# Typed sum of the last layer: eight gathered groups ahead of the dense products, x split in pieces, 25 dense quads instead of 23

**Profiler page.** One profiled execution on the slowest core, in us unless ns is written; L12 is line 12 of the kernel. 1 busy time (PEld: TensorE's weight loads), 2 busy tenths in 40 slices (PEclk: granted clock), 3 DMA queues, 4 the chain that ended last, 5 costly groups with the idle time before them and its releaser, 6 DMA issues. The chain is left out here.

```text
span 3805.8 us, 50786 instructions
## 1 busy us (share of the span) xinstructions
PE 2080.9 (55%) x12274; PEld 1255.8 (33%) x12275; DVE 2466.1 (65%) x6963; ACT 1004.8 (26%) x1696; POOL 2026.7 (53%) x1912
## 2 busy tenths in 40 slices
PE   3988699954661000000000001888887588788877
PEld 1434355531211000000000000666665444444436
DVE  7999754337995677777767764887875554343433
ACT  4955594000110000000000100222221244444421
POOL 2000000002775777777777772777776277777760
PEclk9999899978995555555555555899898589999998
DMA  1100000033110111111111111221212122222211
GB/s 35 67 18 2 18 0 0 17 45 50 27 34 9 15 15 16 15 15 15 15 15 15 16 15 42 53 52 53 53 53 59 56 59 65 67 65 64 68 46 41
DMA packets 129552, 131.89 MB, mean 35 GB/s; under 512 B 58241, under 2 KB 104970, under 8 KB 129322
## 3 DMA queue, kind: packets, MB, share of 16 engines
q0 software_dynamic: 58944, 77.06, 9.6%
q1 hardware_dynamic: 69998, 52.37, 5.6%
q10 hardware_dynamic: 384, 0.00, 0.0%
HBM read 109.93 MB, written 19.37 MB: 34 GB/s over the span
## 5 line engine op out<-in xcount | busy, mean ns | idle before, releaser
L1370 POOL DMA_INDIRECT rows<-ranked_rows,where x800 | 868.2, 1085 | 267.1 <-issue 243.5
L1607 POOL DMA_INDIRECT rows<-x,source x507 | 511.3, 1009 | 228.1 <-issue 221.2
L1355 PE MATMUL edges<-identb,adj 128*128 128x128 bf16 x625 | 83.0, 285 | 915.8 <-DVE mask L1411 880.7
L1817 POOL DMA_INDIRECT rows<-x,spot x435 | 421.3, 968 | 178.2 <-issue 128.0
L1723 PE MATMUL product<-whole,x_part 128*128 128x512 bf16 x1725 | 415.0, 388 | 84.7 <-DVE x_part L781 43.7
L1083 POOL MEMSET a_diag<- 128x8 f32 x1 | 0.1, 104 | 746.1 <-POOLq L112 746.1
L1623 ACT CAST whole<-weighted 128x1600 bf16<-128x1600 uint16 x184 | 276.7, 1524 | 369.1 <-DVE weighted L1636 369.0
L1355 PEld LDWEIGHTS edges<-identb,adj 128*128 (+1 forms) x625 | 65.1, 106 | 933.8 <-issue 879.3
L1418 DVE MAX8 best<-key 128x8 uint32<-128x3200 uint16 x100 | 349.5, 3495 | 14.7 <-DVE key L1415 3.5
L945 PE MATMUL acc<-hop_parts,adj 128*128 128x384 bf16 x1875 | 315.0, 332 | 25.7 <-DVE hop_parts L781 25.7
L1652 DVE TENSOR_TENSOR by_type<-by_type,sums 128x128 f32 x169 | 48.8, 289 | 354.6 <-PE sums L1712 334.4
(11 more groups left out here) (274 smaller groups left out, 4160.7 us busy)
## 6 DMA issues: line engine op xcount, KB each, us to landing
rows<-ranked_rows,where POOLq DMA_INDIRECT x800, 2.4
type_codes<-code SPq DMA_DIRECT2D x23, 400.0 KB, 2.4
weighted<-type_codes SPq DMA_DIRECT2D x23, 400.0 KB, 3.2
rows<-x,source POOLq DMA_INDIRECT x507, 2.6
rows<-x,spot POOLq DMA_INDIRECT x435, 2.6
score<-neighbour_scores SPq DMA_DIRECT2D x4, 832.0 KB, 5.3
rows<-x SPq DMA_DIRECT2D x10, 320.0 KB, 5.5
score<-neighbour_scores SPq DMA_DIRECT2D x4, 768.0 KB, 4.0
```

The source lines that it names most:

```text
L1370: pool.indirect_dma_start(rows[:, b, j, :], None, att.ranked[h], bass.IndirectOffsetOnAxis(ap=where[:, b, j:j + 1], axis=0))\
L1607: pool.indirect_dma_start(rows[:, k % RING, c, :], None, x, bass.IndirectOffsetOnAxis(ap=cols["source"][:, n, c:c + 1], axis=0))\
L1817: pool.indirect_dma_start(rows[:, j, c, :], None, x, bass.IndirectOffsetOnAxis(ap=spot[:, j, c:c + 1], axis=0))\
```

**Starting point.**

| what | value |
|---|---|
| time, median of 3 (lowest, highest) | 3817.25 us (3806.17, 3819.7) |
| the profiled execution: time, span | 3807.82 us, 3805.8 us |
| busy TensorE / VectorE / ScalarE / GpSimd | 55% / 65% / 26% / 53% |
| typed sum: first instructions, first gather | 3027.0, 3028.1 us |
| typed sum: first dense product | 3055.3 us |
| typed sum: last sum's matmuls start and take | 3701.29, 0.91 us |
| typed sum: last add of a product starts | 3706.0 us |
| 3320 to 3440 us: busy PE / DVE / ACT / POOL | 95.42 / 47.71 / 50.73 / 91.96 of 120 us, clock 0.99 |
| first stage: VectorE's extra one-hot of a coded group | 310 ns, 92 of them, 67.7 to 204.0 us |
| first stage, 100 to 230 us: busy PE / DVE / ACT | 118.12 / 125.76 / 114.76 of 130 us |

**Reference program.**

```python
out = x @ W_self_w.T + W_self_b
h = jnp.einsum('nd,rdo->rno', x, W_rel)          # 8 types
msg = h[edge_type, src]
agg = jax.ops.segment_sum(msg, dst, num_segments=n)
deg = jnp.maximum(jax.ops.segment_sum(ones, dst, n), 1.0)[:, None]
out = jax.nn.relu(out + agg / deg)
```

**Change tried.** The constant QUADS goes from 23 to 25, so 100 groups are dense and 161 gathered. The first 8 gathered groups (`FIRST`) are summed by TensorE and added by VectorE before the first dense product; the other 153 are spread over the 625 tile steps. x comes in five pieces, and VectorE splits one piece after each of the first five digits of quad 0; TensorE waits for one piece at a time in quad 0.

```diff
-QUADS, QUAD = 23, 4
+QUADS, QUAD = 25, 4
...
+    FIRST = 8
...
-    for k in range(N):
-        after.setdefault(min(-(-(k + 1) * STEPS // N), STEPS) - 1, []).append(k)
+    for k in range(FIRST, N):
+        after.setdefault(min(-(-(k + 1 - FIRST) * STEPS // (N - FIRST)), STEPS) - 1, []).append(k)
...
-            sp.dma_start(rows_x, x.rearrange("(t p) d -> p t d", p=P)).then_inc(x_loaded, 16)
+            load_pieces(sp, x, rows_x, x_loaded)
...
                     if r == 0 and q == 1:
-                        act.wait_ge(x_split, 1)
+                        act.wait_ge(x_split, TILES // PIECE)
...
-            make(0)
+            for k in range(UN):
+                make(k)
             for r in range(TYPES):
                 take(0, r)
-                if r < UN - 1:
-                    make(r + 1)
-            dve.wait_ge(x_loaded, 16)
-            split(step, nc, lambda j: x_part[:, :, j, :], rows_x, rows_x).then_inc(x_split, 1)
+                if r < TILES // PIECE:
+                    a, b = r * PIECE, (r + 1) * PIECE
+                    dve.wait_ge(x_loaded[r], 16)
+                    split(step, nc, lambda j: x_part[:, a:b, j, :], rows_x[:, a:b, :], rows_x[:, a:b, :])\
+                        .then_inc(x_split, 1)
+            for k in range(FIRST):
+                add_gathered(k)
+                make(k + UN)
...
-            pe.wait_ge(x_split, 1)
+            for k in range(FIRST):
+                sum_rows(k)
             for q in range(QUADS):
                 pe.wait_ge(cast, (q + 1) * TYPES)
                 if q >= 2:
                     pe.wait_ge(added, added_by["quad", q - 2])
                 for t in range(TILES):
+                    if q == 0 and t % PIECE == 0:
+                        pe.wait_ge(x_split, t // PIECE + 1)
```

More of the change, by code:

```diff
@@ L1583, in typed_sum @@
         sums = [g.psum(ctx, "sums", [P, 512], F32) for _ in range(UN)]
-        x_loaded, x_split, vec = (g.sem(ctx, n) for n in ("x_loaded", "x_split", "vec"))
+        x_loaded = [g.sem(ctx, "x_loaded") for _ in range(TILES // PIECE)]
+        x_split, vec = g.sem(ctx, "x_split"), g.sem(ctx, "vec")
         taken, cast, multiplied = (g.sem(ctx, n) for n in ("taken", "cast", "multiplied"))
@@ L1680, in _ @@
                         if s == 0 and q == 0:
-                            dve.wait_ge(x_split, 1)
+                            dve.wait_ge(x_split, TILES // PIECE)
                         take(q + 1, s)
@@ L1693, in _ @@
         def _(pe):
-            count = 0
+            count = FIRST
+            for k in range(FIRST):
+                added_by["gathered", k] = k + 1
             for q in range(QUADS):
```

**Forecast.** It took TensorE, at 618 us slightly longer than the gathers' 606, to bound the typed sum. 17 us won there less 2.5 us lost in the first stage gave about 15 net: 3817 - 15 = 3802 us, range 3782 to 3820.

**Effect.** Slower: a run takes 0.52% more time than it did.

| what | before | after |
|---|---|---|
| median (lowest to highest), 6 runs each | 3814.34 us (3806.17 to 3819.7) | 3835.23 us (3827.67 to 3844.94) |
| ratio, 95% interval | | 1.0052 (1.0033 to 1.0072) |
| span of the profiled execution | 3805.8 us | 3834.6 us |
| first gather of the typed sum | 3028.1 us | 3039.2 us |
| first and last dense product start | 3055.3, 3698.9 us | 3072.3, 3731.3 us |

The typed sum grew by 19.1 us, close to the 20.9 us between the medians.

A forecast was written before the change was run, and what follows sets the result against it.

The forecast's parts named there:

- the limit moves from GpSimd to TensorE: Typed sum of the last layer: with eight gathers fewer, 32 us shorter, TensorE becomes the limit instead of GpSimd's gathers.
- 618 us for TensorE: Typed sum: TensorE's total, 25 quads of 20.5 us work plus 24 quad ends of 4.4 us idle.
- 606 for the gathers: Typed sum: GpSimd's gathers over 25 quads, 6.12 groups a quad at 3.96 us each, 606 us.
- the idle time at the ends: Each quad's end: TensorE waits for two digits' casts, 6.1 us less 0.74 sum and 1.0 tiles, 4.4 us idle.
- a quad of 20.5 us of work: TensorE's work per quad: 25 dense tiles at 0.64 us plus 6.12 gathered groups at 0.74 us.
- forecast 17 us shorter up to its last sum: Typed sum: the last sum ends near 3685 us instead of 3702, 17 us won.
- 0.74: Typed sum: TensorE's cost in us for one gathered group, priced from 6 matmuls in 1.47 us.
- the delay of the first product: Start of the typed sum: dense products wait for the eighth gathered group, starting about 3065 us instead of 3055.
- the first stage: First stage, bound by VectorE: eight more coded groups at 0.31 us each, 2.5 us lost.
- the slower side: Typed sum: row waits stay, quads still take 28 us, kernel ends near 3880; chance of over 0.5% slower 0.11.

**Why the prediction was wrong.**

The forecast was a gain of 15 us (3802, range 3782 to 3820); measured was a loss of 21 us (3814.3 to 3835.2, ratio 1.0052, interval 1.0033 to 1.0072).

**Main cause.** At the end of each of 24 quads TensorE waits 3.2 to 5.2 us for the last casts, at 22 of them for two, and behind 21 of these waits it first works at 1.2 instead of 2.4 GHz. That makes TensorE slower than the gathers it was to keep up with: the 25 quads took 659.0 us from the first product to the last. With those waits filled by useless matmuls, digits as late as ever, the clock was 0.98 to 1.00 from 3100 to 3680 us, the same 25 quads took 617.2 us, and the kernel 3783.15 us. With the last digits taken before the last gathered group the waits for casts were 0.9 us in all, the clock was 1.00 from 3100 to 3640 us, the 25 quads took 604.0 us, and the kernel 3779.23 us.

**Right: the limit moves from GpSimd to TensorE.** The forecast had 618 us for TensorE against 606 for the gathers. After the change TensorE waits for no rows in 3200 to 3640 us (59.4 us before), and GpSimd waits 58.4 us for TensorE. The 606 for the gathers was near, too: the 604.0 us above are a stretch in which they set the pace.

**Right: the idle time at the ends.** The forecast was 4.4 us each, because six groups in a quad leave two digits for the end instead of one. It was 98.5 us over 24 ends, 4.1 each.

**Wrong, and the step that failed: a quad of 20.5 us of work, priced from matmuls at full clock.** 25 x 20.5 + 24 x 4.4 = 618 us holds only while the engine comes back from its wait at full clock. The trace of the kernel before held the signs. Of its 22 ends 16 had a wait for casts, of 3.2 us or less, and at eight of these (3082, 3157, 3184, 3242, 3357, 3443, 3502 and 3587 us, waits of 2.44 to 3.13 us) matmuls behind the wait were slow; in a second trace of that kernel it was six of 16. The end that the forecast was priced from, at 3414.67, was one of the quick ones: six matmuls in 1.47 us behind a wait of 3.10 us. One of the slow ones, behind nearly the same wait, took 2.73 us for as many (start us, us, instructions, [idle before]):

```profile
3241.98 2.73 PE L1723 MATMUL product<-whole,x_part 128*128 128x512 bf16 x6 [3.13 <-ACT whole L1623]
```

With waits of 3.2 to 5.2 us the exception became the rule: behind one of 4.54 us nine matmuls took 3.82 us instead of 1.95. The price was 659.0 - 617.2 = 42 us, 1.7 us an end, so that the typed sum, forecast 17 us shorter up to its last sum, came out 19 us longer. That the sum without it was sound is shown by the filled ends: 617.2 us against the 618 forecast. That they meet within 1 us is partly luck. The ends were shorter than forecast (4.1 instead of 4.4 us each), and behind the first quad the six matmuls of a gathered group mostly took 0.67 us to the next start where the forecast had 0.74; the first quad itself and three ends that were still partly slow made up for it.

The Trainium skill, "TensorE: Matmul & The Clock Gate", section "Wait — 56ns, not 53.3ns?", gives 426.7 ns from start to start for 512 columns at the low level and 215.7 at the full one; the trace agrees, with 424 and 216 ns. What would have saved the forecast is to treat each lengthened wait as a possible fall of the clock.

**Too high: the delay of the first product, and the first stage.** The first product was forecast 37 us after the first gather instead of 27; it came at 33 (3072.3 - 3039.2). The head alone (eight groups summed ahead and x split in pieces, with 23 quads) made the kernel faster, 3798.58 us, ratio 0.9965 (0.9953 to 0.9978); the likely reason, not shown by itself, is that summing eight groups meanwhile uses time in which TensorE was idle. Coding eight more groups in the first stage, forecast at 2.5 us, took about 1.8.

**Wrong mechanism for the slower side.** The way to a slower kernel that the forecast named was that TensorE's waits for rows stay although the ends grow (3880 us). In 3200 to 3640 us they vanished; what took their place was slow work, which shows in no list of waits, only in the duration of matmuls and the granted clock.

**The parts do not add.** The two extra quads alone, in the kernel before, gave 3816.29 us (+0.12%), the head alone -0.35%, both +0.52%. The head takes eight groups out of the quads, so that 22 of 25 have only six, instead of 14: more of the long ends, where TensorE already sets the pace. GpSimd's waits for TensorE in 3200 to 3640 us go along: 9.4 us with the head alone (none over the usual gap of 0.3 us), 29.9 with the quads alone, 58.4 with both. That this accounts for all of the difference was not tried.

**What to carry to other kernels.**

When work is moved from the engine that sets the pace to TensorE, price a quad or tile from the places where TensorE has just waited, not from its best stretch: every wait that grows can bring slow matmuls behind it. Here the waits for casts grew from 41.0 to 98.5 us in all, and the slow work cost 42 us more. Before adding work, look at what closes each round: here two small instructions ordered after a wait (two digits of about 0.57 us each, behind the last sum) held up two casts, and taking them earlier was worth 56 us. A low granted clock in a window is a cost only if TensorE is the limit there; the waits of the other engine tell which it is.

**What the hardware showed besides.**

Useless matmuls can pay. 18 of them in each wait, 3.09 us of work, shortened the kernel from 3835.23 to 3783.15 us, 42.0 us of it in the typed sum. Removing the cause of the waits gave a little more, 3779.23 us.

The fall is not a matter of one wait's length alone. In the kernel before, the clock held behind a wait of 3.21 us (at 3329) and fell behind one of 2.44 us (at 3443). After waits of 3.23 us in the changed kernel the matmuls behind were at full rate in one case and slow in the other (timeline after):

```profile
3262.89 1.46 PE L1736 MATMUL product<-whole,x_part 128*128 128x512 bf16 x3 [3.23 <-ACT whole L1626]
...
3288.07 0.82 PE L1736 MATMUL product<-whole,x_part 128*128 128x512 bf16 x3 [3.23 <-ACT whole L1626]
```

GpSimd's gathers stretch beside a long fp32 subtraction of VectorE but not beside its casts (timeline of the kernel before, at the split of x):

```profile
3041.20 3.48 DVE L778 CAST x_part<-whole 128x3200 bf16<-128x3200 f32 x1
3041.70 0.94 POOL L1607 DMA_INDIRECT rows<-x,source  x1 [0.30 <-issue]
...
3044.71 3.49 DVE L779 TENSOR_TENSOR whole<-whole,x_part 128x3200 f32<-128x3200 f32 x1
3045.45 3.57 POOL L1607 DMA_INDIRECT rows<-x,source  x1 [0.30 <-issue]
```

The longest gather, 4.25 us, lies beside the second subtraction (3051.76, 3.49 us). With x split in instructions of 0.82 us the longest gather took 1.48 us. How much of the head's 14 us this is was not measured.
